# The output bias added to the residual by accumulating DMA transfers instead of by VectorE

### Which function is being tuned?

```python
h = gelu(einsum('bsh,bhi->bsi', x, Wi[e]) + bi[e])         # 512 -> 2048
o = einsum('bsi,bih->bsh', h, Wo[e]) + bo[e]               # 2048 -> 512
r = o + x
y = (r - mean(r)) * rsqrt(var(r) + 1e-12) * gamma[e] + beta[e]
x0, x1, x2, x3 = y[..., 0::4], y[..., 1::4], y[..., 2::4], y[..., 3::4]
out = (x0*ct + x1*st, -x0*st + x1*ct, x2*cp + x3*sp, -x2*sp + x3*cp)
```

### Which lines change?

VectorE's addition of the bias and its two waits go. GpSimd instead reads the batch's expert index into a register, waits for the residual, and issues four DMA transfers, one per row block, each of which reads the bias row from HBM, broadcast to 128 partitions, and adds it to the block of the residual in SBUF. GpSimd does this after the stores of the former batch's first two row blocks. VectorE now waits for all four transfers before it reads the first sum.

```diff
             def take_rows(b, s):
 
-                dve.wait_ge(residual_ready, SB * b + s + 1)
+                dve.wait_ge(residual_ready, 16 * SB * (b + 1))
                 dve.wait_ge(rows_summed, SB * b + s + 1)
...
-            def add_bias(b, s):
-
-                dve.wait_ge(param_landed, 16 * (b + 1))
-                dve.wait_ge(residual_landed, 16 * (b + 1))
-                dve.tensor_tensor(x_residual[:, s, :], x_residual[:, s, :], param[:, 2, :],
-                                  ALU.add).then_inc(residual_ready, 1)
...
-                        if t >= TILES // 2 and j % 2:
-                            add_bias(b, (t - TILES // 2) // 2)
...
+            def add_bias(b):
+
+                e = pool.value_load(expert[0:1, bass.ds(b, 1)], min_val=0, max_val=E - 1)
+                pool.wait_ge(residual_landed, 16 * (b + 1))
+                for s in range(SB):
+                    pool.dma_start(x_residual[:, s, :], params[bass.ds(e, 1), 2, :].to_broadcast([P, H]),
+                                   accum_op=ALU.add).then_inc(residual_ready, 16)
+
...
                 if former is not None:
                     for s in range(SB // 2):
                         finish_rows(former, s)
+                add_bias(b)
                 if copy_of(b):
                     make_tables(b)
...
             pool.memset(minus_half[:], -0.5).then_inc(constant_ready, 1)
+            pool.wait_ge(expert_landed, 16)
```

### What does the profiler show before the change?

One profiled execution on the slowest core, in us unless ns is written; L12 is line 12 of the kernel. 1 busy time (PEld: TensorE's weight loads), 2 busy tenths in 40 slices (PEclk: granted clock), 3 DMA queues, 4 the chain that ended last, 5 costly groups with the idle time before them and its releaser, 6 DMA issues.

```text
span 719.8 us, 9326 instructions
## 1 busy us (share of the span) xinstructions
PE 704.2 (98%) x3086; PEld 579.6 (81%) x3086; DVE 432.4 (60%) x582; ACT 328.1 (46%) x432; POOL 119.6 (17%) x156
## 2 busy tenths in 40 slices
PE   7999999999999999999999999999999999999993
PEld 4888888888888888888888888888888888888882
DVE  4433474566855578455775548655585556845658
ACT  5544454444444454444454444543454444544432
POOL 0030010002300042000410004100041000504006
PEclk9999999999999999999999999999999999999997
DMA  7524235353253533525244442534326352363201
GB/s 252 205 100 163 88 114 208 103 162 127 90 204 123 168 102 97 223 102 163 99 161 159 131 160 83 215 139 139 123 93 228 109 165 105 113 224 102 73 15 58
DMA packets 28752, 98.83 MB, mean 137 GB/s; under 512 B 3522, under 2 KB 3650, under 8 KB 27714
## 3 DMA queue, kind: packets, MB, share of 16 engines
q1 hardware_dynamic: 26210, 90.79, 37.0%
q0 software_dynamic: 2240, 7.34, 2.6%
q10 hardware_dynamic: 288, 0.52, 0.2%
HBM read 90.25 MB, written 8.39 MB: 137 GB/s over the span
## 4 chain that ended last, share of the span: by engine, by line
PE 96%; DVE 2%; DMA 1%; issue 1%; SPq 0%; ACT 0%; DVEq 0%
PE h_bank L230 16%; PE h_bank L232 16%; PE h_bank L231 16%; PE row_bank L232 16%; PE row_bank L230 16%; PE row_bank L231 16%; DMA w_raw<-weights_dram 1%; DVE stats L461 0%; DVE rows L455 0%; DVE turned_rows L581 0%; DMA expert<-experts_dram 0%; DVE result L488 0%; DVE w_low L559 0%; DVE crossed L471 0%; SPq L159 0%
## 5 line engine op out<-in xcount | busy, mean ns | idle before, releaser
L443 DVE TENSOR_TENSOR w_low<-w_raw,w_high 128x1024 fp32r<-128x1024 f32 x126 | 154.4, 1226 | 163.3 <-ACT w_high L330 163.3
L330 ACT CAST w_high<-w_raw 128x1024 fp32r<-128x1024 f32 x126 | 132.5, 1052 | 160.2 <-PE row_bank L232 159.4
L230 PE MATMUL h_bank<-x_high,w_high 128*128 128x512 f32 x512 | 200.0, 391 | 2.4 <-DVE w_low L559 2.4
L232 PE MATMUL h_bank<-x_high,w_low 128*128 128x512 f32 x512 | 199.8, 390 | 0.0
L231 PE MATMUL h_bank<-x_low,w_high 128*128 128x512 f32 x512 | 199.8, 390 | 0.0
L230 PE MATMUL row_bank<-w_high,h_high 128*128 128x512 f32 x512 | 199.2, 389 | 0.0
L231 PE MATMUL row_bank<-w_low,h_high 128*128 128x512 f32 x512 | 199.2, 389 | 0.0
L232 PE MATMUL row_bank<-w_high,h_low 128*128 128x512 f32 x512 | 199.2, 389 | 0.0
L335 ACT ACTIVATE hidden<-h_bank,bias 128x512 f32<-128x512 f32 x128 | 88.3, 690 | 201.9 <-PE h_bank L232 201.9
L448 DVE TENSOR_TENSOR h_low<-hidden,h_high 128x512 fp32r<-128x512 f32 x128 | 88.6, 692 | 108.2 <-ACT h_high L338 107.9
L230 PEld LDWEIGHTS h_bank<-x_high,w_high 128*128 128x128 f32 x512 | 96.4, 188 | 23.1 <-DVE w_low L559 3.1
(11 more groups left out here) (47 smaller groups left out, 252.8 us busy)
## 6 DMA issues: line engine op xcount, KB each, us to landing
w_raw<-weights_dram SPq DMA_DIRECT2D x126, 512.0 KB, 3.3
x_residual<-x_rows_dram SPq DMA_DIRECT2D x8, 1024.0 KB, 5.8
x_raw<-xT_dram SPq DMA_DIRECT2D x30, 256.0 KB, 5.2
out_dram<-result POOLq DMA_DIRECT2D x28, 256.0 KB, 2.4
param<-params_dram SPq DMA_DIRECT2D x8, 768.0 KB, 7.9
w_raw<-weights_dram SPq DMA_DIRECT2D x4, 256.0 KB, 5.3
out_dram<-result SPq DMA_DIRECT2D x4, 256.0 KB, 2.0
x_raw<-xT_dram ACTq DMA_DIRECT2D x2, 256.0 KB, 3.4
```

The source lines that it names most:

```text
L230: pe.matmul(bank, s_high, m_high, start=first, stop=False)
L232: return pe.matmul(bank, s_low, m_high, start=False, stop=last)
L330: act.copy(w_high[:, slot, :], w_raw[:, slot, :]).then_inc(w_high_ready, 1)
L443: dve.tensor_tensor(w_low[:, slot, :], w_raw[:, slot, :], as_f32(w_high[:, slot, :]), ALU.subtract).then_inc(w_split, 1)
```

### How long did it take before?

| | |
|---|---|
| time, median of 3 runs (lowest to highest) | 720.37 us (720.18 to 721.06) |
| the profiled execution's own time | 721.63 us |
| its span | 719.8 us |
| TensorE busy | 704.2 us (98%) |
| VectorE busy | 432.4 us (60%) |
| ScalarE busy | 328.1 us (46%) |
| GpSimd busy | 119.6 us (17%) |
| DMA, hardware queue q1 | 90.79 MB, 37.0% of 16 engines' span |
| DMA, GpSimd's queue q0 | 7.34 MB, 2.6% |

### Faster or slower?

Run time stayed within half a per cent, up by 0.26%.

The changed kernel took 722.62 us (median of 9 runs, 721.25 to 724.51), against 720.43 us for the kernel before (9 runs, 719.85 to 721.87). The ratio is 1.0026, with a 95% interval of 1.0016 to 1.0035: slower by 1.2 to 2.5 us. The forecast was 720.4 us with a range of 719.7 to 721.5. The profiled execution of the changed kernel took 724.51 us, the slowest of the nine; its span is 722.9 us.

What follows compares the result with a forecast made beforehand. The prediction took TensorE to bound the kernel in its steady part; 0 us removed and 0 us added on the path gave 720.4 us, no change, with a range of 719.7 to 721.5 us.

Steps and rivals of the forecast that it cites:

- TensorE bounds the steady part: In one batch's stretch TensorE is busy 87.00 of 87.00 us at granted clock 1.00, VectorE 54.48 us, GpSimd 14.07 us.
- VectorE's 27 us of additions are worth nothing: 32 additions off VectorE, 3.4 us per batch, only become more waiting; no matmul starts earlier, 0 us removed on the path.
- Four issues, priced like a store's 595 ns: On GpSimd per batch, about 2.4 us, at 2 us each 8 us, against idle times of 9 and 11 us.
- A transfer lands like a store, in 2.4 us: DMA engines, 41% busy in a batch, fit an eighth more bytes even at several times a store's price.
- The strongest way to slower: Accumulating transfers take about 96 us per batch, weight tiles come late, TensorE waits: about 740 us; chance of slower 0.09.
- Added on the path, 0 us: Per batch, four 256 KB transfers and a register load on GpSimd fit idle time and delay nothing: 0 us.

### Why was the prediction wrong?

The main cause: GpSimd's final drain, the instruction with which its sequencer ends the program, grows with the number of transfers that GpSimd has issued, and with 60 instead of 28 it ends last and holds up the end by 1.3 us. It took 4.03 us with 28 transfers, 4.68 us with 36 and 6.64 us with 60: (4.684 - 4.033) / 8 = 0.081 us for each of the first 8 added, (6.642 - 4.684) / 24 = 0.082 us for each of the next 24. About 1.6 us of each of these drains stand beside GpSimd's last addition, which starts within 0.1 us of the drain and takes 1.61 us; the rest goes by the count. It does not go by packets or by kind of transfer: 32 plain copies into a spare buffer (4,800 packets on GpSimd's queue) gave 6.65 us, 32 accumulating transfers (6,848 packets) 6.64 us, and 8 accumulating transfers of four times the size (6,464 packets) 4.68 us.

In the kernel before, the drain ended 1.3 us ahead of SyncE's, so about 16 more transfers would have been free (an estimate, 1.3 / 0.081); 32 cost 2.61 us of drain, of which 1.3 us came onto the end. The trace shows the same amount: from the last result to the end of the span it took 2.47 us before and 3.81 us after.

Two runs show that this is the cause. With the additions kept and only the 32 transfers added, the kernel took 721.45 us against 720.13, a ratio of 1.0021 (1.0011 to 1.0031); with all of the change kept and one drain put earlier, where nobody waited for GpSimd, it took 720.51 us, a ratio of 1.0005 (0.9996 to 1.0013), against 1.0026 (1.0016 to 1.0035) for the change as it is. The first run shows that the transfers alone bring a loss of this size, the second that it goes when the drain is worked off early.

The Trainium skill, "VectorE: DVE Perf Modes", section "The DRAIN you can't avoid", tells of drains from the program's preamble and postamble that are constant, about 12 ns, on all five engines. At the start of the kernel before, four engines' drains agree (7 to 10 ns), and GpSimd's took 169 ns. Whether the drains that close the kernel are among those that the page means, no run shows: SyncE's is as short (7 ns), but GpSimd's took 4.0 to 6.6 us and was not constant, so here the measurement decides.

Point by point:

- TensorE bounds the steady part, and VectorE's 27 us of additions are worth nothing: right. TensorE was busy 87.00 of 87.00 us in a batch before and after, and with the additions left out altogether (and no transfers) the kernel took 720.31 us against 720.13.
- Four issues, priced like a store's 595 ns, make 2.4 us and fit into GpSimd's idle times of 9 and 11 us: too low, but the conclusion held. An issue took 1,404 ns by the page's mean, the four span about 3.6 us per batch, and no engine waited for GpSimd in a batch. In the last batch GpSimd's table work follows the issues at once. There GpSimd had 2.3 us to spare before its next work in the kernel before, and none after: it came to that work about 0.6 us late, which nobody waited for.
- A transfer lands like a store, in 2.4 us, and an eighth more bytes fit even at several times that: the sizes were wrong, the conclusion held. An accumulating transfer landed 8.1 us after its issue (plain copies of the same row: 6.2 us), the bytes grew by a twelfth (98.83 to 107.22 MB), and in the steady part TensorE never waited for weights.
- The strongest way to slower is accumulating transfers ten times as slow as stores, which would give 740 us: this did not happen. They were 3.4 times as slow to land (8.1 / 2.4), and the DMA engines' share in a batch rose from 0.41 to 0.47.
- Added on the path, 0 us: this step failed. The sum priced the transfers where they are issued and where they land, and ended with the last result. It left out the 2.47 us behind the last result, where every engine drains; GpSimd's drain stood there at 4.03 us, on no row of the page, which doesn't count it as busy. The missed term is 1.3 us.
- The range of 719.7 to 721.5 us followed from that sum and so held only the noise of the kernel before.

What else there is of the 2.2 us: in the kernels with the accumulating transfers the tail is 0.23 us longer (9.34 us from the start of the last matmul to that of the last result in three of three, 9.10 or 9.11 us in the other three, the kernel before among them). GpSimd's small addition for the first row block's deviation took 0.74 us there instead of 0.18; why is not settled. Drain and tail make about 1.6 us, inside the loss's interval of 1.2 to 2.5 us. The rest goes with executions whose TensorE clock was granted lower on average. Of the changed kernel's nine, six had a mean granted clock of 0.987 to 0.992 and took 722.40 to 724.51 us; the three at 0.993 or 0.994 took 721.25 to 721.62 us. That is 1.2 to 1.6 us above 720.05 us, the median of the kernel before in those 27 of its 32 executions beside the experiments that had 0.993 or more. With all of the change kept and one drain put earlier, 9 of 11 executions had 0.993 or more, so the change's work at the start doesn't suffice to lower it; why six of nine were lower stays open.

The later start in the profile after (1.55 us at the first matmul into the output rows) goes with that execution, the slowest of nine; no run shows it to come from the change. Its first matmul on data started late, and TensorE's granted clock was 1.2 GHz until about 15 us. In the profiled execution of the kernel before, the clock was down as well, 0.57 of full on average from 10 to 14 us. With the same added work at GpSimd's start, the three other kernels with added transfers came to that matmul at 18.06 to 18.27 us, earlier than the kernel before in its profile (19.51 us).

### What carries over to other kernels?

Moving work from one engine with idle time to another brought nothing here, where a third engine bounds the kernel, and made it slower by what the move adds behind the last result: read the final drains and who reaches the end last before calling a change free. Count the transfers that GpSimd issues: here each made the final drain 0.08 us longer, for 256 KB as for 1 MB, and that cost time once the 1.3 us of slack were used up. So fewer and larger ones, or a drain in an idle stretch of GpSimd, keep this off the end. When issues are merged, look at what the next work will now collide with: the merged transfer kept the drain short and lost 1.4 us elsewhere.

### What did the runs show of the hardware?

- GpSimd's drain grows with the transfers issued since the drain before it. A drain in the middle, behind 59 transfers, took 5.56 us, and the final one, with one transfer since, 1.80 us, of which the last addition running beside it takes 1.61 us. What the drain does for each transfer the trace doesn't show.
- Accumulating into SBUF costs more on the queue than copying there: 144 packets per 256 KB transfer instead of 80 ((6,848 - 2,240) / 32 and (4,800 - 2,240) / 32), and 8.1 us instead of 6.2 us to landing.
- VectorE's work was much slower beside GpSimd's in these places: with one 1 MB transfer issued just ahead of GpSimd's table work, a weight split of VectorE took 5.37 us instead of 1.23. In the changed kernel a split of the hidden values beside this work took 2.96 us instead of 0.69 and a weight split 2.05 us instead of 1.23 (at 664.66 and 667.54 us), without a wait of TensorE. The profile doesn't show what slowed them.
